# Ten tables on chip, ids repeated through a DRAM scratch, dense turned once, tables placed in pairs

## The edit

The table of index 6 joins the on-chip tables, so that ten are looked up and 16 are gathered (64 indirect DMAs); the groups go from five to four for each tile, and rows have three buffers instead of two. Only the first three tables' ids are spread by TensorE; all ids, as fp16, are stored once in a DRAM scratch, and the other seven tables' ids are read back repeated over 128 partitions. The split of the marks changes: ScalarE marks 22 blocks instead of 14, VectorE 64 instead of 62. Lookups of neighbouring tables end in one PSUM pair and are placed into `xt` by one copy. Dense is turned once, for all tiles, and kept contiguous in `dense_t`, which layer 1 reads; `xt` has 28 slots for each sample instead of 32, and `interact` uses 27 of them.

```diff
+    SLOTS = 28
     M = F - 1
+    RB = 3
+    SPREAD = 3
+
+    REPEATS = [(3, 5), (5, 10)]
     TR = 125
     TB = 4
-    WIDE = 3
-
-
-    small = [f for f in range(T) if tables[f].shape[0] == TR * 8]
-    small += [4, 5]
+
+
+    small = [0, 3, 4, 5, 6, 15, 16, 19, 20, 25]
     K = len(small)
     tc_of = [tables[f].shape[0] // TR for f in small]
     TCM = max(tc_of)
-    by_vector = [{8: (7, 6)[i % 2], 10: 8}[tc_of[i]] for i in range(K)]
+    by_vector = [6, 6, 7, 7, 8, 6, 6, 6, 6, 6]
+
+    twos = [[0], [1, 2], [3, 4], [5, 6], [7, 8], [9]]
+    two_of = [j for j, two in enumerate(twos) for i in two]
+    assert all(small[two[-1]] - small[two[0]] == len(two) - 1 for two in twos)
...
     gathered_f = [f for f in range(T) if f not in small]
-    groups = [[7, 8, 9, 10], [11, 12, 13, 14], [22, 23, 24, 25], [2, 3, 18, 19], [0, 15]]
-    assert sorted(s for g in groups for s in g) == sorted([0] + [f + 1 for f in gathered_f])
+    groups = [[8, 9, 10, 11], [12, 13, 14, 15], [22, 23, 24, 25], [2, 3, 18, 19]]
+    assert sorted(s for g in groups for s in g) == [f + 1 for f in gathered_f]
...
-        ids_t = sb("ids_t", [P, B], F16)
-        pick = sb("pick", [P, K, TR], F16)
-        ids_wide = sb("ids_wide", [TR, WIDE, B])
+        ids_t = sb("ids_t", [K, B], F16)
+        pick = sb("pick", [K, SPREAD, TR], F16)
+        ids_wide = sb("ids_wide", [P, K, B], F16)
...
-        distance = sb("distance", [TR, 2, B])
+        distance = sb("distance", [TR, 3, B])
         hot = sb("hot", [TR, 2, TCM, B], F32R)
-        rows = sb("rows", [P, 2, NG, D])
+        rows = sb("rows", [P, RB, NG, D])
         dense_sb = sb("dense_sb", [P, NT, D])
-        xt = sb("xt", [D, B, S])
+        dense_t = sb("dense_t", [D, B])
+        xt = sb("xt", [D, B, SLOTS])
         z_wide = sb("z_wide", [P, M, S])
         z = sb("z", [P, ZC * P])
...
-        w1_last = sb("w1_last", [D, N1])
...
-        y = sb("y", [1, P, NT])
+        ids_by_table = nc.dram_tensor("ids_by_table", [K, B], F16, kind="Internal").ap()
+
+        y = distance[0:1, 0, :].rearrange("o (p t) -> o p t", t=NT)
+
+        w1_last = h1[:].rearrange("p c s -> p (c s)")
 
...
-        h_bank = [ps("h_bank0"), ps("h_bank1")]
+        h_both = ps("h_both", 1024)
+        h_bank = [h_both[:, 0:512], h_both[:, 512:1024]]
         t_bank = ps("t_bank")
         m_bank = ps("m_bank")
-        spread_bank = [h_bank[0], h_bank[1], m_bank]
+        spread_bank = [m_bank, t_bank, x_bank[1]]
         gram = g_bank[:].rearrange("p (h x) -> p h x", h=2)[:, :, 0:16 * M].rearrange("p h (i f) -> p f h i", f=M)
-        small_bank = [g_bank[:, 0:512], g_bank[:, 512:1024]]
+        small_bank = [g_bank, h_both]
...
+        def wait_for_ids(eng, i):
+            if i < SPREAD:
+                eng.wait_ge(ids_wide_ready, i + 1)
+            else:
+                eng.wait_ge(ids_repeated[0 if i < REPEATS[0][1] else 1], 16)
+
 
...
+            sp.dma_start(ids_sb[:], ids.rearrange("(p t) f -> p t f", p=P)).then_inc(ids_loaded, 16)
+            def repeat_ids(k):
+                a, b = REPEATS[k]
+                ids_of = ids_by_table[a:b, :].rearrange("k b -> (k b)").rearrange("(o n) -> o n", o=1)
+                sp.dma_start(ids_wide[:, a:b, :].rearrange("p k b -> p (k b)"),
+                             ids_of.to_broadcast([P, (b - a) * B])).then_inc(ids_repeated[k], 16)
+
             load_table(0)
             load_table(1)
+            sp.wait_ge(ids_t_ready, 1)
+            sp.dma_start(ids_by_table[:], ids_t[:]).then_inc(ids_stored, 16)
+            load_table(2)
+            sp.wait_ge(ids_stored, 16)
+            repeat_ids(0)
             sp.dma_start(dense_sb[:], dense.rearrange("(p t) d -> p t d", p=P)).then_inc(dense_loaded, 16)
-            for i in range(2, TB):
+            load_table(3)
+            repeat_ids(1)
+            for i in range(TB, K):
+
+                sp.wait_ge(hi_ready, i - TB + 1)
+                sp.wait_ge(lo_ready, 2 * (i - TB) + 2)
                 load_table(i)
             sp.dma_start(w1_dense[:], W_top1[0:D, :]).then_inc(w1_loaded, 16)
             first = D + F * (F - 1) // 2
-            sp.dma_start(w1_last[:], W_top1[first:first + D, :]).then_inc(w1_loaded, 16)
-            for i in range(TB, K):
-
-                sp.wait_ge(hi_ready, i - TB + 1)
-                sp.wait_ge(lo_ready, 2 * (i - TB) + 2)
-                load_table(i)
+            sp.dma_start(w1_last, W_top1[first:first + D, :]).then_inc(w1_loaded, 16)
             sp.wait_ge(w1_cleared, 1)
             for k, to, first, n in pair_loads:
                 sp.dma_start(w1_pairs[to:to + n, k, :], W_top1[first:first + n, :]).then_inc(weights_loaded, 16)
...
+                if t >= RB:
...
+                    pool.wait_ge(x_turned, NX * (t - RB + 1))
...
-            def spread(i):
-                if i >= WIDE:
-
-                    pe.wait_ge(ids_wide_ready, i - WIDE + 1)
-                pe.matmul(spread_bank[i % WIDE][0:TR, 0:B], pick[:, i, :], ids_t[:], start=True,
-                          stop=True).then_inc(ids_spread, 1)
-
             def spread_ids():
                 pe.wait_ge(consts_ready, 3)
                 pe.wait_ge(ids_float, 1)
@@ -258,50 +277,60 @@
                     mm = pe.transpose(x_bank[0][0:K, t * P:t * P + P], ids_f[:, t, :], ident[:])
                 mm.then_inc(ids_turned, 1)
                 pe.wait_ge(ids_t_ready, 1)
-                for i in range(WIDE):
-                    spread(i)
+                pe.wait_ge(pick_ready, 1)
+                for i in range(SPREAD):
+                    pe.matmul(spread_bank[i][0:TR, 0:B], pick[:, i, :], ids_t[:], start=True,
+                              stop=True).then_inc(ids_spread, 1)
+
+            def turn_dense():
+                pe.wait_ge(dense_loaded, 16)
+                for t in range(NT):
+                    mm = pe.transpose(x_bank[0][:, t * P:t * P + P], dense_sb[:, t, :], ident[:])
+                mm.then_inc(dense_turned, 1)
 
             def look_up(i, q):
                 pe.wait_ge(hi_ready, i + 1)
-                if i >= 2:
-
-                    pe.wait_ge(small_placed, i - 1)
+                j = two_of[i]
+                if j >= 2:
+
+                    pe.wait_ge(small_placed, j - 1)
+                at = (i - twos[j][0]) * 512
+                bank = small_bank[j % 2][:, at:at + 512]
...
+                    mm = pe.transpose(x_bank[n % 2][:, k * P:k * P + P], rows[:, t % RB, place_of[s], :], ident[:])
...
-                            mm = pe.matmul(gram[S * j:S * j + S, :, half, i], xt[:, s, :], xt[:, s, 0:M],
+                            mm = pe.matmul(gram[S * j:S * j + F, :, half, i], xt[:, s, 0:F], xt[:, s, 0:M],
...
-                    pe.matmul(h1_out(c), w1_dense[:, c * P:c * P + P], xt[:, t * P:t * P + P, 0], start=(c < 2),
+                    pe.matmul(h1_out(c), w1_dense[:, c * P:c * P + P], dense_t[:, t * P:t * P + P], start=(c < 2),
...
                 look_up(i, i % 2)
-                if i + WIDE < K:
-                    spread(i + WIDE)
-                if 1 <= i <= NX:
-                    turn_group(0, i - 1)
+                if i == 1:
+                    turn_dense()
+                if 2 <= i <= NX + 1:
+                    turn_group(0, i - 2)
             for t in range(NT):
                 interact(t)
...
-                dve.wait_ge(ids_wide_ready, i + 1)
+                wait_for_ids(dve, i)
...
-                        nc.vector.tensor_scalar(hot[:, q, c, :], ids_wide[:, i % WIDE, :], row_of[:, c:c + 1], None,
+                        nc.vector.tensor_scalar(hot[:, q, c, :], ids_wide[0:TR, i, :], row_of[:, c:c + 1], None,
...
+                if i == 2:
+                    dve.wait_ge(dense_turned, 1)
+                    nc.vector.tensor_copy(dense_t[:], x_bank[0][:]).then_inc(dense_kept, 1)
+                if 2 <= i - 1 <= NX + 1:
+                    place_on_dve(0, i - 3)
             dve.wait_ge(w1_loaded, 32)
...
-                act.wait_ge(ids_wide_ready, i + 1)
+                if i < SPREAD:
+                    widen(i)
+                wait_for_ids(act, i)
+                if i > 0:
+
+                    act.wait_ge(hot_ready_s, sum(tc_of[:i]) - sum(by_vector[:i]))
                 for c in range(by_vector[i], tc_of[i]):
-                    nc.scalar.activation(distance[:, c % 2, :], ids_wide[:, i % WIDE, :], ACT.Abs,
+                    nc.scalar.activation(distance[:, c - by_vector[i], :], ids_wide[0:TR, i, :], ACT.Abs,
                                          bias=row_of[:, c:c + 1], scale=-1.0).then_inc(distance_ready, 1)
                 for c in range(by_vector[i], tc_of[i]):
                     act.wait_ge(distance_ready, sum(tc_of[:i]) - sum(by_vector[:i + 1]) + c + 1)
-                    nc.scalar.activation(hot[:, q, c, :], distance[:, c % 2, :], ACT.Relu, bias=1.0,
+                    nc.scalar.activation(hot[:, q, c, :], distance[:, c - by_vector[i], :], ACT.Relu, bias=1.0,
```

(116 more changed lines are left out.)

51 lines of the change are left out of this document (17 added, 34 removed).

## The program it belongs to

```python
# 512 samples, D = 128; 26 tables of 1000, 1250, 12500 or 125000 rows
e = jnp.stack([tbl_f[ids[:, f]] for f in range(26)], axis=1)          # [512, 26, 128], f32
combined = jnp.concatenate([dense[:, None, :], e], axis=1)            # F = 27
interactions = jnp.einsum('bfd,bgd->bfg', combined, combined)
iu, ju = jnp.triu_indices(27, k=1)                                    # 351 pairs
z = jnp.concatenate([dense, interactions[:, iu, ju], dense], axis=1)  # 607 columns
h = jnp.maximum(z @ W_top1 + b_top1, 0.0)                             # 512
h = jnp.maximum(h @ W_top2 + b_top2, 0.0)                             # 256
y = h @ W_top3                                                        # [512, 1]
```

## The kernel as it stood

| | |
|---|---|
| Median of three runs | 119.28 us |
| Profiled execution: its own time / its span | 117.52 / 115.7 us |
| Busy over the span: TensorE, GpSimd, VectorE, ScalarE | 95.7, 75.3, 61.4, 55.0 us |
| Busy from 20 to 50 us: TensorE, VectorE, ScalarE, GpSimd | 29.7, 28.7, 29.0, 24.2 us |
| ScalarE from 30 to 40 us | 9.97 of 10 us |
| ScalarE, first stage: high part of a table of 1000 / 1250 rows; place a looked-up table; copy spread ids out | 1060 / 1256 ns; 1112 ns; about 620 ns |
| Blocks marked by ScalarE in two steps | 723 + 624 ns for one alone; two together 1.33 + 1.14 us |
| One block marked by VectorE | 486 ns |
| ScalarE's last place but one in the first stage ends | 49.21 us |
| Last lookup's 20 products (1250 rows) | from 47.87 to 52.64 us |
| TensorE idle from 50 us on, waiting for gathered rows | 3.8 us |
| Chain that ended last | GpSimd's gathers 62%, "issue" 19%, TensorE 11%, DMA 4% |

### One profiled run, no edit

The page is one execution under the profiler, slowest core; times in us unless marked ns, Lnnn a source line. Parts: engine busy times, 40 slices in busy tenths (PEclk is TensorE's granted clock), DMA queues, the critical chain, the costliest instruction groups (busy, mean ns, idle before and its releaser), DMA issues.

```text
span 115.7 us, 3460 instructions
## 1 busy us (share of the span) xinstructions
PE 95.7 (83%) x1481; PEld 78.1 (68%) x1481; DVE 61.4 (53%) x155; ACT 55.0 (48%) x103; POOL 75.3 (65%) x76
## 2 busy tenths in 40 slices
PE   0327999999999999995799998989787189959892
PEld 0114678887787666873688976989576088947790
DVE  6868987997998999950052413542104202315021
ACT  5009959999999999903223220414122121402121
POOL 3777877777877778787777777767767766000000
PEclk9999999999999999999999999999999976999999
DMA  1999997174678428102112112211211211000000
GB/s 27 287 265 242 292 256 229 48 222 148 171 218 200 128 75 228 38 23 67 52 51 72 47 51 62 57 45 54 65 51 51 68 45 45 23 6 6 0 0 1
DMA packets 6451, 11.62 MB, mean 100 GB/s; under 512 B 2976, under 2 KB 3488, under 8 KB 6437
## 3 DMA queue, kind: packets, MB, share of 16 engines
q1 hardware_dynamic: 4261, 6.96, 21.9%
q0 software_dynamic: 2176, 4.46, 13.7%
HBM read 11.41 MB, written 0.00 MB: 99 GB/s over the span
## 4 chain that ended last, share of the span: by engine, by line
POOL 62%; issue 19%; PE 11%; DMA 4%; POOLq 1%; ACT 1%; DVE 0%
POOL rows L240 62%; PE h_bank L339 3%; PE g_bank L312 2%; DMA rows<-in_tbl,ids_sb 2%; PE h_bank L331 2%; PE m_bank L350 2%; DMA ids_sb<-in_ids 2%; PE t_bank L350 2%; POOLq L72 1%; PE x_bank L296 1%; PE m_bank L358 1%; ACT zt L556 0%; PE t_bank L326 0%; ACT h L565 0%; DVE y L481 0%
## 5 line engine op out<-in xcount | busy, mean ns | idle before, releaser
L240 POOL DMA_INDIRECT rows<-in_tbl,ids_sb x68 | 74.4, 1095 | 21.6 <-issue 20.4
L433 DVE TENSOR_SCALAR hot<-ids_wide,row_of 125x512 fp32r<-125x512 f32 x62 | 26.4, 486 | 4.0 <-ACT ids_wide L528 4.0
L274 PE MATMUL g_bank<-hot,table_hi 125*128 125x512 f32 x76 | 22.8, 440 | 1.1 <-ACT table_hi L508 0.8
L279 PE MATMUL g_bank<-hot,table_lo 125*128 125x512 f32 x76 | 19.5, 401 | 0.0
L274 PEld LDWEIGHTS g_bank<-hot,table_hi 125*128 125x128 f32 x76 | 14.3, 201 | 7.0 <-DVE hot L433 2.8
L279 PEld LDWEIGHTS g_bank<-hot,table_lo 125*128 125x128 f32 x76 | 14.9, 197 | 3.4
L312 PE MATMUL g_bank<-xt 128*32 128x26 f32 x1024 | 13.3, 194 | 4.3 <-issue 2.8
L312 PEld LDWEIGHTS g_bank<-xt 128*32 128x32 f32 x1024 | 11.2, 109 | 6.9 <-issue 5.9
L296 PE MATMUL x_bank<-ident,rows 128*128 128x128 f32 x68 | 11.0, 277 | 3.9 <-DMA rows<-in_tbl,ids_sb 3.8
L339 PE MATMUL h_bank<-zt,w_pairs 128*128 128x128 f32 x96 | 13.3, 302 | 1.1 <-ACT zt L556 1.0
L339 PEld LDWEIGHTS h_bank<-zt,w_pairs 128*128 128x128 f32 x96 | 12.7, 215 | 1.8 <-ACT zt L556 1.8
(11 more groups left out here) (44 smaller groups left out, 73.8 us busy)
## 6 DMA issues: line engine op xcount, KB each, us to landing
table<-in_tbl SPq DMA_DIRECT2D x7, 448.0 KB
table<-in_tbl SPq DMA_DIRECT2D x2, 560.0 KB
rows<-in_tbl,ids_sb POOLq DMA_INDIRECT x68, 4.0
w<-in_W_top SPq DMA_DIRECT2D x1, 512.0 KB
table<-in_tbl SPq DMA_DIRECT2D x7, 52.0 KB
dense_sb<-in_r_dense_features SPq DMA_DIRECT2D x1, 256.0 KB, 6.3
w_dense<-in_W_top SPq DMA_DIRECT2D x1, 256.0 KB, 8.9
w_last<-in_W_top SPq DMA_DIRECT2D x1, 256.0 KB, 9.9
```

The lines of the kernel that those rows point to most:

```text
L240: pool.indirect_dma_start(rows[:, t % 2, place_of[s], :], None, tables[s - 1], bass.IndirectOffsetOnAxis(ids_sb[:, t, s - 1:s], 0),).then_ ...
L274: pe.matmul(small_bank[q], table_hi[:, q, c * D:c * D + D], hot[:, q, c, :], start=(c == 0), stop=False)
L279: mm = pe.matmul(small_bank[q], table_lo[:, q, c * D:c * D + D], hot[:, q, c, :], start=False, stop=(c == tc_of[i] - 1))
L433: nc.vector.tensor_scalar(hot[:, q, c, :], ids_wide[:, i % WIDE, :], row_of[:, c:c + 1], None, ALU.is_equal).then_inc(hot_ready_v, 1)
```

## Forecast, written ahead of the run

Gathers (tile 3 near 96.5 us) and TensorE (95.1) were taken as nearly meeting bounds; about 14 us more gave a span of 110.5, 5.2 less, or 114.1 us. Predicted: 114.0 us, 8 in 10 between 111.3 and 117.3.

## On the chip

Run time went down by 2.9%.

The kernel after took 113.4 to 113.7 us. The kernel before, beside it, took 119.4 us in the median of four runs (118.8 to 119.9). The ratio on record is 0.9711, with a 95% interval of 0.9649 to 0.9774. Run again later beside other experiments it came to 0.9624 (0.9538 to 0.971), 113.3 to 114.2 us. The forecast was 114.0 us, between 111.3 and 117.3.

What follows compares the result with a forecast made beforehand.

Steps and rivals of the forecast that it cites:

- Gathers set the end before: End of the kernel before: GpSimd's last gather ends about 95.2, tile 3 starts at 100.7; TensorE alone would start it at 94.
- The last would end near 91 us: GpSimd's 64 gathers: some 38 at 1.47 us from 2.8 to 58.5, then 26 at 1.25 us, so about 91.
- Both bounds would nearly meet at tile 3: Tile 3's start: near 96.5 by GpSimd's gathers with transfer, turning and placing, 95.1 by TensorE's three tiles.
- The first interaction at 58.5: End of the first stage: full ScalarE runs some 8 us over its old end, first interaction at 58.5 instead of 53.8.
- The start of the stage: First stage: some 8 us of added ScalarE work counted from its old end at 49.2.
- placing two tables by one copy: ScalarE in the first stage: paired placing saves about 0.5 us.
- ScalarE's marks hold the last lookup: First stage: ScalarE, full and given eight more blocks of about 1.24 us (9.9 us), holds up the last lookup.
- 12.2 us for a tile: TensorE's tiles: 13.4 us without waits, less 1 us for contiguous dense columns and 0.2 for fewer turns; three from 58.5.
- The dense layer got shorter: TensorE's dense layer: 0.123 us a product instead of 0.25 from contiguous columns, 1 us off each tile.
- 14 us from tile 3's start to the end: Last tile: from tile 3's start to the end about 14 us, where it was 15.
- The 5.2 us: Whole kernel: the forecast fall of the span, to 110.5 us.

## Looking back

### Why the prediction was right, and where its steps were not

The main cause of the gain is that one table fewer is gathered, so that GpSimd's 64 gathers end before TensorE needs their last rows: the last one starts at 90.5 us instead of 96.75, and TensorE's waits for rows, 3.8 us before, are gone. With an unused gather for each tile put back into the kernel after, 68 again, it took 119.0 us instead of 113.6, and no measurable gain was left over the kernel before (ratio 1.0054, 0.9989 to 1.0118). So without the missing gathers there is no gain.

This cause alone does not bring all of it. With only those four gathers taken out of the kernel before, so that it leaves one table out and does all else as it was, the ratio was 0.9822 (0.9735 to 0.9908), about half to two thirds of what the whole change brings (0.9711, and 0.9624 when run again). Even that holds for three of its twelve runs; nine had a mean granted clock of 0.957 or less and took 117.5 to 119.9 us, so that the median of all twelve was 118.1 us, as that of the kernel before beside them was 118.0. With dense read contiguously as well the ratio was 0.9777 (0.9658 to 0.9895), none of four runs had so low a clock, and tile 3's interaction started at 96.8, as in the kernel after. These intervals overlap, so how the rest of the gain divides between the contiguous reads and the other edits is not shown. The third buffer of rows and the 27 instead of 32 columns were not tried alone.

- **Gathers set the end before: right. The last would end near 91 us: right, but partly by luck.** It ended at 91.4, and its rows landed at 94.0. The trace of the kernel before had been misread: its last gather started at 96.75 and ended at 97.7, and not at 95.2, as the piece of 2.51 us from 95.50 is the last gather but one, from its start to its landing. And up to 51.81 us there were 31 gathers of 1.58 us each, not 33 of 1.47. At 1.58 us up to the expected 58.5 the forecast would have been 94.4. It came to 91.4 because the first stage ended 3.6 us sooner than forecast and a gather in it took 1.52 us. An earlier start of the lookups, tried alone in the kernel before, moved the first interaction 1.25 us forward and tile 3's not at all; that kernel took 1.4% longer, which is not explained.
- **Both bounds would nearly meet at tile 3, at 96.5 by the gathers and 95.1 by TensorE: right in sum, by the other bound.** It started at 96.8, set by TensorE; the rows had 0.5 us to spare. A start of the lookups delayed by 1.8 us cost the kernel after 2.6 us in time and 1.2 us in the profiled span.
- **The first interaction at 58.5: wrong, 54.9.** Two terms failed. The start of the stage was taken as unchanged; but the 2.2 us clearing that VectorE did ahead of the turned ids is gone, its nine copies there are cut to three, and the lookups start at 7.5 instead of 10.2 us. And placing two tables by one copy was put at 0.5 us in all: such a copy takes 1.20 us where one table alone takes 1.23, so ScalarE saves 4 us. With tables placed one by one the first interaction came at 57.1, and the kernel took 116.2 to 117.0 us. Nor did ScalarE's marks hold the last lookup: TensorE had no wait from 19.3 us to the end of the lookups. The stage's own length, from the first lookup to the first interaction, grew from 43.6 to 47.3 us for a tenth table.
- **12.2 us for a tile: wrong, 13.9, 13.2 and 14.9.** The dense layer got shorter as forecast, 1.16 instead of 2.00 us, but the step counted all of it. Behind it the pairs can be turned only once VectorE and ScalarE have transposed and packed them, and from the start of the dense layer to that turning tile 1 went from 2.27 to 1.88 us, so 0.4 us. In tile 3 it was 1.88 and 1.89, nothing. The rest is TensorE's waits that the profile gives no releaser for, 5.1 us in these three tiles instead of 1.8; the forecast had no term for their growth. That the wait for rows used to cover part of these is likely and was not tried.
- **14 us from tile 3's start to the end: wrong, 15.0 as before**, for the same reason as the dense layer above.

The terms missed by 3.6 us one way (first interaction) and by 5.3 and 1.0 us the other (three tiles, the end). The forecast took the later of two bounds, the gathers', and that one was off by only 0.3 us, so the profiled span came to 111.8 us where 110.5 was forecast: it fell by 3.9 us and not by 5.2. That the time of 114.0 came closer still is luck. The 5.2 us were taken off the median of 119.28, while the profiled execution before had taken 117.52. As a ratio the forecast was 0.956, and 0.971 and 0.962 were measured. In the end the tenth table costs 1.0 us at the first interaction: with it the stage is 3.7 us longer, pairing included, and 2.7 us of that are met by the earlier start.

### What to carry to other kernels

When the path that ends last is a queue of equal issues, taking some out of it pays only up to the next bound. Work that bound out in the same way. Expect an earlier start elsewhere to be worth nothing as long as the queue sets the end, and to count once it does not: here 1.25 us earlier won nothing before the change, and 1.8 us later cost 1.2 us or more after it.

Count the queue's last items in the timeline of its engine and not in the chain that ended last, which leaves the queue as soon as another item's landing is what was waited for.

When an engine that is full gets more work, look for what it wastes. Ahead of the first product that can be clears and copies that nobody needs yet; elsewhere it can be copies that write single words far apart, which here could write two for the price of one. A shorter product saves only what is not in the shadow of another engine's chain.

### What the runs showed of the hardware

Scattered accesses cost up to twice as much. TensorE read dense at 112 or 128 bytes a column in about 2.0 us for eight products, side by side in 1.16 us; ScalarE wrote 512 single words for each partition, 112 bytes apart, in 1.23 us, and 1024 words in adjacent twos in 1.20 us. The Trainium skill, "Advanced Engine Details and Errata", section "Memory Cachelines", says that it takes two hits on a 16-byte line of SBUF for full speed; the two measurements agree with it.

The granted clock went with those reads as well, in the kernels with 64 gathers. Of the 16 runs with 64 gathers and strided dense reads 12 had a mean granted clock of 0.957 or less; of the 27 with 64 gathers and contiguous reads none had. With 68 gathers it is no rule: of ten runs of the kernel after with its four gathers put back, dense contiguous, three had a clock of 0.957. In one execution with strided reads it was 0.50, the lower level of 1.2 GHz, from 105 to 110 us, behind the last interaction, a wait of 1.63 us in it and the strided dense layer, and the pair layer took 4.80 us instead of 2.94:

```profile
102.77 0.81 PE L312 MATMUL g_bank<-xt 128*32 128x26 f32 x71 [1.63 <-issue]
103.51 2.00 PE L331 MATMUL h_bank<-xt,w_dense 128*128 128x128 f32 x8
105.39 0.87 PE L326 MATMUL t_bank<-ident,z 128*128 128x128 f32 x3
106.83 4.80 PE L339 MATMUL h_bank<-zt,w_pairs 128*128 128x128 f32 x24 [0.57 <-ACT zt L556]
```

In the kernel before with 64 gathers and contiguous reads there was the same wait, of 1.71 us, and then a shorter dense layer and 0.7 us of idleness, and the clock stayed at 1.0. Why the strided reads should bring it down is open.

Waits of TensorE of 0.2 to 2.1 us without a releaser fall into the interactions of every kernel here, where one product follows the other every 14 ns, or right behind them. The trace of the kernel after shows 11 transfers on the instruction queue after 50 us, 0.18 MB in all, so 16 KB each. They go with the waits: each of the ten such waits in the kernels before and after ends 2.2 to 2.7 us after the start of one of these transfers (one starts at 97.97, and the wait of 1.56 us ends at 100.42). The Trainium skill, "Runtime: NRT & Kernel Launch", section "Instruction fetch mechanics", says that instructions are refilled in 16 KiB blocks of 256 and that the cost is mostly hidden. The sizes agree; if these waits are that refill, it is not hidden here, but no run took the instructions away to show it.
